# Gated linear attention in float32: q kept as one unpadded tile, with score and state products per head parity in quadrant tiles of TensorE

**Profile.** One profiled execution on the slowest core, in us unless ns is written; L12 is line 12 of the kernel. 1 busy time (PEld: TensorE's weight loads), 2 busy tenths in 40 slices (PEclk: granted clock), 3 DMA queues, 4 the chain that ended last, 5 costly groups with the idle time before them and its releaser, 6 DMA issues.

```text
span 1137.3 us, 20586 instructions
## 1 busy us (share of the span) xinstructions
PE 1052.4 (93%) x7928; PEld 877.6 (77%) x7928; DVE 679.1 (60%) x1235; ACT 441.4 (39%) x738; POOL 109.3 (10%) x115
## 2 busy tenths in 40 slices
PE   6888888888888899799999999999999999999997
PEld 4677676767676777688888888888888888888886
DVE  6787878687878787753553543643633734634524
ACT  3455454545455554431341331431522511512511
POOL 3221212121212222000000000000000000000000
PEclk8999999999999999999999999999999999999999
DMA  7580202020202021700000000000000000000000
GB/s 265 230 264 10 80 0 87 0 88 0 88 0 88 0 70 35 307 1 1 1 19 1 1 18 0 0 18 0 0 18 0 18 0 0 18 0 0 19 1 20
DMA packets 16949, 50.22 MB, mean 44 GB/s; under 512 B 1745, under 2 KB 10385, under 8 KB 16145
## 3 DMA queue, kind: packets, MB, share of 16 engines
q1 hardware_dynamic: 16912, 49.72, 12.5%
HBM read 45.52 MB, written 15.73 MB: 54 GB/s over the span
## 4 chain that ended last, share of the span: by engine, by line
PE 77%; DVE 12%; issue 5%; ACT 4%; SPq 1%; DMA 1%; DVEq 1%; POOL 0%; ACTq 0%; POOLq 0%
PE ps L639 51%; PE ps L401 10%; PE ps L717 5%; PE ps L453 3%; DVE q L1008 2%; PE ps L520 2%; PE ps L509 1%; DVE q L993 1%; ACT og L821 1%; DVE x_lo L983 1%; DVE rounded L1150 1%; DVE og L1102 1%; DVE small L1103 1%; PE ps L537 1%; ACT decay L775 1%
## 5 line engine op out<-in xcount | busy, mean ns | idle before, releaser
L925 ACT ACTIVATE hf<-ps,scales 128x512 f32<-128x512 f32 x128 | 88.0, 688 | 342.3 <-PE ps L639 342.2
L639 PE MATMUL ps<-ha_hi,wh1r 128*128 128x512 f32 x512 | 200.0, 391 | 0.0
L639 PE MATMUL ps<-ha_lo,wh1r 128*128 128x512 f32 x512 | 199.3, 389 | 0.0
L639 PE MATMUL ps<-hb_lo,wh2r 128*128 128x512 f32 x512 | 199.2, 389 | 0.0
L639 PE MATMUL ps<-hb_hi,wh2r 128*128 128x512 f32 x512 | 199.2, 389 | 0.0
L1263 DVE CAST ha_hi<-hf 128x512 fp32r<-128x512 f32 x64 | 27.4, 428 | 158.2 <-ACT hf L925 158.2
L639 PEld LDWEIGHTS ps<-ha_hi,wh1r 128*128 128x128 f32 x512 | 96.1, 188 | 22.7 <-issue 1.9
L639 PEld LDWEIGHTS ps<-hb_hi,wh2r 128*128 128x128 f32 x512 | 96.1, 188 | 20.0
L639 PEld LDWEIGHTS ps<-hb_lo,wh2r 128*128 128x128 f32 x512 | 96.1, 188 | 20.0
L639 PEld LDWEIGHTS ps<-ha_lo,wh1r 128*128 128x128 f32 x512 | 96.1, 188 | 19.5
L1263 DVE CAST hb_hi<-hf 128x512 fp32r<-128x512 f32 x64 | 31.9, 499 | 126.8 <-ACT hf L925 126.8
(11 more groups left out here) (138 smaller groups left out, 1869.3 us busy)
## 6 DMA issues: line engine op xcount, KB each, us to landing
stage<-dw SPq DMA_DIRECT2D x32, 352.0 KB, 3.3
dw<-in_wh SPq DMA_DIRECT2D x2, 4096.0 KB, 27.6
xs<-in_xT SPq DMA_DIRECT2D x8, 512.0 KB, 3.9
xtok<-in_x SPq DMA_DIRECT2D x8, 512.0 KB, 3.8
wh1r<-dw SPq DMA_DIRECT2D x1, 4096.0 KB, 14.6
wh2r<-dw SPq DMA_DIRECT2D x1, 4096.0 KB, 15.1
out<-x SPq DMA_DIRECT2D x7, 512.0 KB, 2.9
dw<-in_w SPq DMA_DIRECT2D x1, 3072.0 KB, 14.1
```

Source lines behind the costliest of these rows:

```text
L639: last = nc.tensor.matmul(dst, as_is(w[:, c, m * P:(m + 1) * P]), as_is(half[:, c, :]), start=c == 0 and half is h_hi, stop=c == n - 1 and ...
L925: nc.scalar.activation(hf[:, m % 2, :], ps[:, m % 4, :], ACT.Gelu, scale=scales[:, layer + 1, m:m + 1]).then_inc(gelu_done, 1)
```

**Old kernel.**

- median of three executions: 1137.91 us (1134.68 to 1145.01)
- profiled execution, its own time: 1139.21 us
- span in the trace: 1137.3 us
- TensorE (PE) busy: 1052.4 us, 93%
- VectorE (DVE) busy: 679.1 us, 60%
- ScalarE (ACT) busy: 441.4 us, 39%
- GpSimd (POOL) busy: 109.3 us, 10%

**Task.**

```python
def _gla_scan(q, k, v, g):
    S0 = jnp.zeros((q.shape[-1], v.shape[-1]), q.dtype)
    def step(S, inp):
        qt, kt, vt, gt = inp
        S = jnp.exp(gt)[:, None] * S + kt[:, None] * vt[None, :]
        return (S, qt @ S)
    return jax.lax.scan(step, S0, (q, k, v, g))[1]
...
q = (x @ Wq).reshape(b, t, H, HK).transpose(0, 2, 1, 3) * scale     # k and v alike
gl = x @ gk_w1 @ gk_w2 + gk_b
g = jax.nn.log_sigmoid(gl) / GATE_NORM
o = jax.vmap(jax.vmap(_gla_scan))(q, k, v, g)
o = o * jax.lax.rsqrt(jnp.mean(o * o, axis=-1, keepdims=True) + EPS) * rms_w
o = o.reshape(b, t, DV) * jax.nn.silu(x @ Wg)
return o @ Wo
...
x = _layernorm(x + _L0_attn_ref(x, ...), axis=-1)
x = _layernorm(x + _L0_ffn_ref(x, ...), axis=-1)   # 256 -> 1024 (gated) -> 1024 -> 1024 -> 256
```

**Patch.**

`q2` loses its parity dimension and its zeros: it holds q for both heads in the 128 partitions, and each VectorE step on it is one instruction over 128 partitions where two over 64 stood. The level products and the products with the state become one product per parity over 64 rows, each level with one bank per parity (3 and 4 for level 0, 6 and 7 for all others), so level l+1 waits for the copy of level l. `att` is laid out parity first. The heads' outputs go to `bank_o[h % 2]` for a pair of batches at a time, so square, gate product and sum are two instructions over 1024 columns per tile in place of four over 512. The orders of TensorE, VectorE and ScalarE are changed around this, and `rounded` gets two buffers.

```diff
@@ -93,7 +93,7 @@
         bank_x = 3
         bank_o = [4, 5]
         bank_s = [6, 7]
-        bank_lev = [bank_x] + [bank_s[l % 2] for l in range(LEVELS - 1)]
+        bank_lev = [(bank_x, bank_o[0])] + [tuple(bank_s)] * (LEVELS - 1)
         pair_1 = [0, 2, 6]
 
 
@@ -143,8 +143,8 @@
 
         ex = a_("ex", [P, G, C])
         tot = a_("tot", [P, G, C])
-        q2 = a_("q2", [P, G, 2, C])
-        att = a_("att", [P, G, 2, SUB])
+        q2 = a_("q2", [P, G, C])
+        att = a_("att", [P, 2, G, SUB])
         state = a_("state", [P, NSUB, G, HV])
         vg = a_("vg", [P, 2 * B * DV])
         v = vg[:, 0:B * DV].rearrange("p (b n) -> p b n", b=B)
...
@@ -313,6 +315,13 @@
         def pair(rows, i):
             return rows.rearrange("p (h b) c -> p h b c", h=HP)[:, :, 2 * i:2 * i + 2, :]
 
+        def by_parity(rows):
+            return rows.rearrange("p (h r n) -> p r h n", r=2, n=HV)
+
+        def rrms_at(b, h):
+            at = (b // 2) * 2 * H + (h % 2) * H + (b % 2) * HP + h // 2
+            return rrms[:, at:at + 1]
+
         def g_vg(t, j):
             return t * NG + (7 + j)
 
...
@@ -434,24 +439,27 @@
                      wa_hi[:, c, off:off + DV], wa_lo[:, c, off:off + DV]) for c in range(KC)])
                 last.then_inc(g_done, 1)
 
-            def level(t, l):
+            def level(t, l, first):
 
 
                 s = 1 << l
-                pe.wait_ge(q_ready, t * NQ + HP + l)
+                wait_alone(pe, q_ready, t * NQ + HP + l)
                 if l == 0:
-                    pe.wait_ge(g_out, t * NG + 7)
+                    wait_alone(pe, g_out, t * NG + 7)
+                    if not first:
+                        wait_alone(pe, o_free, t * 2)
                 else:
-                    pe.wait_ge(k_ready, t * LEVELS + l)
-                    if l < 3:
-                        pe.wait_ge(diag_out, t + 1)
+                    wait_alone(pe, k_ready, t * LEVELS + l)
+                    if l == 1:
+                        wait_alone(pe, diag_out, t + 1)
                     else:
-                        pe.wait_ge(lev_out, t * LEVELS + l - 1)
+                        wait_alone(pe, lev_out, t * LEVELS + l)
                 for g in range(G):
                     for c in range(NSUB):
-                        right = q2[:, g, :, sub(c)].rearrange("p h (n s) -> p h n s", s=2 * s)[:, :, :, s:2 * s]
-                        last = nc.tensor.matmul(ps[sub(c), bank_lev[l], g * SUB:(g + 1) * SUB], k[:, g, sub(c)],
-                                                right, start=True, stop=True)
+                        for par in range(2):
+                            right = q2[head(par), g, sub(c)].rearrange("p (n s) -> p n s", s=2 * s)[:, :, s:2 * s]
+                            last = nc.tensor.matmul(ps[sub(c), bank_lev[l][par], g * (SUB // 2):(g + 1) * (SUB // 2)],
+                                                    k[head(par), g, sub(c)], right, start=True, stop=True)
                 last.then_inc(lev_done, 1)
 
             def diag(t, first):
@@ -487,39 +495,51 @@
                     for h in range(H)]).then_inc(wo_done, 1)
 
             def transpose_k(t, hp):
-                pe.wait_ge(lev_out, t * LEVELS + LEVELS - 1 + hp)
+                pe.wait_ge(lev_out, t * LEVELS + LEVELS)
                 pe.wait_ge(k_ready, t * LEVELS + LEVELS)
                 for b in range(B):
                     g = hp * B + b
-                    last = nc.tensor.transpose(ps[:, bank_s[1 - hp], b * P:(b + 1) * P], k[:, g, :], ident)
+                    last = nc.tensor.transpose(ps[:, bank_s[hp], b * P:(b + 1) * P], k[:, g, :], ident)
                 last.then_inc(kt_done, 1)
 
+            def o_cols(b, h):
+                at = (b % 2) * (H // 2) * HV + (h // 2) * HV
+                return bank_o[h % 2], slice(at, at + HV)
+
             def attend_own(t, b, first):
 
-                wait_alone(pe, lev_out, t * LEVELS + LEVELS)
-                if b < 2:
+                if b == 0:
+                    wait_alone(pe, lev_out, t * LEVELS + LEVELS)
                     wait_alone(pe, g_out, g_vg(t, 4))
                     if not first:
-                        wait_alone(pe, y_out, t * B - 1 + b)
-                else:
-                    wait_alone(pe, o_out, t * B + b - 1)
+                        wait_alone(pe, y_out, t * B)
+                elif b == 2:
+                    wait_alone(pe, o_free, t * 2 + 1)
                 for h in range(H):
                     g, par = (h // 2) * B + b, h % 2
+                    bank, cols = o_cols(b, h)
                     for c in range(NSUB):
-                        nc.tensor.matmul(ps[sub(c), bank_o[b % 2], h * HV:(h + 1) * HV],
-                                         att[sub(c), g, par, :], v[sub(c), b, h * HV:(h + 1) * HV],
-                                         start=h == 0, stop=False, skip_group_check=True)
+                        last = nc.tensor.matmul(ps[sub(c), bank, cols], att[sub(c), par, g, :],
+                                                v[sub(c), b, h * HV:(h + 1) * HV], start=b % 2 == 0 and h < 2,
+                                                stop=False, skip_group_check=True)
+                if b % 2:
+                    last.then_inc(own_done, 1)
 
             def attend_state(t, b):
 
-                pe.wait_ge(q_ready, t * NQ + NQ)
-                pe.wait_ge(st_mid, t * B + b + 1)
-                for h in range(H):
-                    g, par = (h // 2) * B + b, h % 2
+                wait_alone(pe, q_ready, t * NQ + NQ)
+                wait_alone(pe, own_done, t * 2 + b // 2 + 1)
+                wait_alone(pe, st_mid, t * B + b + 1)
+                for hp in range(HP):
+                    g = hp * B + b
                     for c in range(NSUB):
-                        last = nc.tensor.matmul(ps[sub(c), bank_o[b % 2], h * HV:(h + 1) * HV], q2[:, g, par, sub(c)],
-                                                state[:, c, g, :], start=False, stop=True, skip_group_check=True)
-                last.then_inc(o_done, 1)
+                        for par in range(2):
+                            bank, cols = o_cols(b, 2 * hp + par)
+                            last = nc.tensor.matmul(ps[sub(c), bank, cols], q2[head(par), g, sub(c)],
+                                                    state[head(par), c, g, :], start=False, stop=True,
+                                                    skip_group_check=True)
+                if b % 2:
+                    last.then_inc(o_done, 1)
 
             def new_state(t, half):
 
@@ -552,43 +572,43 @@
                     pe.wait_ge(w_split, 2)
                     pe.wait_ge(consts_in, 5 * 16)
                 token_group(t, 0)
-                level(t, 0)
+                level(t, 0, first)
                 diag(t, first)
                 token_group(t, 1)
-                level(t, 1)
                 token_group(t, 2)
+                level(t, 1, first)
                 token_group(t, 3)
-                level(t, 2)
                 token_group(t, 4)
+                level(t, 2, first)
                 token_group(t, 5)
+                token_group(t, 6)
                 if not first:
                     transpose_o(t - 1, 0)
-                level(t, 3)
-                token_group(t, 6)
+                level(t, 3, first)
                 token_group(t, 7)
                 if not first:
                     project_o(t - 1, 0)
                     transpose_o(t - 1, 1)
-                level(t, 4)
+                level(t, 4, first)
+                if not first:
+                    project_o(t - 1, 1)
+                    transpose_o(t - 1, 2)
                 if not last:
                     pe.wait_ge(x_split, t + 2)
                     nxt(0)
-                if not first:
-                    project_o(t - 1, 1)
-                    transpose_o(t - 1, 2)
-                level(t, 5)
+                level(t, 5, first)
+                if not first:
+                    project_o(t - 1, 2)
+                    transpose_o(t - 1, 3)
                 if not last:
                     nxt(1)
                     nxt(2)
-                if not first:
-                    project_o(t - 1, 2)
-                    transpose_o(t - 1, 3)
                 transpose_k(t, 0)
+                transpose_k(t, 1)
+                if not first:
+                    project_o(t - 1, 3)
                 if not last:
                     nxt(3)
-                transpose_k(t, 1)
-                if not first:
-                    project_o(t - 1, 3)
                 attend_own(t, 0, first)
                 attend_own(t, 1, first)
                 new_state(t, 0)
@@ -598,11 +618,11 @@
                 attend_state(t, 1)
                 if not last:
                     nxt(5)
+                new_state(t, 1)
                 attend_own(t, 2, first)
-                new_state(t, 1)
+                attend_own(t, 3, first)
                 if not last:
```

(165 more changed lines are left out.)

**Forecast.** TensorE and VectorE, neither full, wait for each other in turn; about 4 us idle and 1.4 us busy time less 1 us for pairs make 4.4 us a tile, 35 us in all, giving 1103 us, range 1086 to 1127.

**Outcome.** Change in run time: -3.8%.

The kernel after takes 1095.86 us (median; 1095.04 to 1096.96) against 1138.74 us beside it: the ratio is 0.9619, 95% interval 0.9574 to 0.9665, so it is faster by 3.8%, some 43 us. The range of the forecast held it; the forecast point was 7 us higher.

The account below looks back on a forecast made before the run.

Parts of the forecast that it names:

- What bounds the attention half: Attention half, 58 us a tile: neither TensorE (busy 48.8 us) nor VectorE (45.4 us) is full; they wait for each other in turn.
- VectorE was to lose about 7 us a tile: VectorE's q multiplications: half their time goes, about 7 us a tile with level 0's, nearly all between TensorE's waits.
- One premise behind it: VectorE's q multiplications: a 128-partition instruction should last as long as a 64-partition one over the same columns.
- Level products at no cost: TensorE's level products: twice as many instructions of half the width, 1.3 us a level as before, costing nothing more.
- The feared serial narrow products: Level products: narrow products in separate quadrants do not overlap, levels last 2.6 us each, giving 1165 us; slower had chance 0.05.
- State products, 1.4 us a tile: TensorE's products with the state: fall from 19.7 us towards 12.5 us as quadrant products, 1.4 us a tile.
- Idle time: TensorE's waits on VectorE in a tile: of some 9 us idle about 4 goes, before 1 us is given back for pairs.
- one for the pairs of batches: Tile's end, ahead of level 0: outputs leaving by pairs add about 1.5 us latency; the sum deducts 1 us a tile.
- TensorE's busy time: TensorE in an attention tile: 1.4 us of busy time goes, from the state products.
- The count of tiles: Attention half: the saving of 4.4 us a tile is taken over eight tiles, 35 us in all.

**Why the prediction held: VectorE's q work was on TensorE's path, and the clock, which it left out, made the gain larger.**

- **What bounds the attention half** was said to be both engines, waiting for each other in turn, 58 us a tile. This held: all of TensorE's idle time that the profile gives a releaser for in three tiles before, 27.2 us, ended on VectorE instructions. The main cause of the measured outcome is the one that was named first, fewer VectorE multiplications of q: the kernel before with only half of these multiplications (the odd heads' left out) took 1095.8 us, the kernel with the whole change 1095.9 us, and the changed kernel with the multiplications cut in two again took 1142.0 us, as long as the kernel before (ratio 1.003, interval 0.9996 to 1.006). By inner tiles, which lost 44.6 us in all, 33.4 us come back with the cut and 11.2 us are the other parts'; the cut kernel's first tile, 10.3 us longer than before, offsets these, and why it is longer stays open.
- **VectorE was to lose about 7 us a tile**; it lost 6.7 (45.4 to 38.7 us by the stretches of one tile). One premise behind it failed: a multiplication over 128 partitions was to last as long as one over 64. For levels 1 to 5 it lasts 1450 ns on average against 879 ns, so these saved 1.6 us a tile (26.4 us in three tiles against 21.7) and not 4.4. The reason is not the partition count: at level 0 the 128-partition instruction takes 694 ns, as the 64-partition ones do at best, and the long ones overlap GpSimd's multiplication of k (see the last section). The sum came out near by luck, as terms that the prediction did not have moved the other way: level 0's two instructions of 1298 ns became one of 694 ns (1.9 us saved for the 1.3 of a half), the split of the next x, which ran for 1899 ns, runs for 1209 ns in its new place, and gate products and sums by pairs take 4.8 us a tile for 5.5.
- **Level products at no cost**: held. 384 quadrant instructions of 32 columns a tile take 6.8 us, where 192 of 64 columns took 7.7 us. The feared serial narrow products, at 2.6 us a level, did not come: a level's 64 instructions take 1.1 us.
- **State products, 1.4 us a tile**: 1.5 us (11.8 us in three tiles before, 7.2 after).
- **Idle time**: four of nine microseconds were to go, less one for the pairs of batches, net 3; 3.9 went. The four were not worked out from the rows. What the pairs cost shows as the 1.5 us wait ahead of level 0, for the gate product that frees its second bank; it stands where a wait of 2.2 us for q stood.
- **The step that was mis-sized is TensorE's busy time.** The prediction counted 1.4 us a tile there, and 4.1 us went. It priced all of TensorE's work by its durations and left its clock out. In the kernel before, each inner tile had two stretches at half clock (the level of 1.2 GHz), as the granted clock by stretch shows (one tile from 249.83 to 278 us, then the inside of its two slow stretches; columns time, PE, PEld, DVE, ACT, POOL, clock, DMA share, GB/s):

```profile
249.83:254.00 4.17, 2.82 (x35) 2.51 (x36) 3.35 (x3) 0.73 (x3) 0.92 (x2) 0.68 0.00 0
...
262.00:266.00 4.00, 3.83 (x44) 3.31 (x45) 3.96 (x6) 1.74 (x3) 1.74 (x1) 1.00 0.00 0
...
270.00:274.00 4.00, 2.39 (x8) 2.00 (x9) 3.49 (x4) 0.46 (x1) 0.40 (x1) 0.73 0.00 0
274.00:278.00 4.00, 3.28 (x46) 2.98 (x45) 1.98 (x5) 1.89 (x3) 0.62 (x1) 0.84 0.00 0
...
251.50:254.50 3.00, 3.00 (x34) 2.60 (x31) 2.33 (x2) 0.00 (x0) 1.29 (x1) 0.50 0.00 0
272.00:275.00 3.00, 3.00 (x12) 2.68 (x11) 1.49 (x3) 0.60 (x1) 0.00 (x0) 0.50 0.00 0
```

- The first lies right behind TensorE's wait of 2.5 us for the copy of the diagonal scores, the second right behind its wait of 2.4 us for the split of x. A level's 32 instructions take 1.86 us in the first and 1.15 us at full clock. From the timeline before (start, duration):

```profile
251.18 1.86 PE L453 MATMUL ps<-q,k 128*64 128x64 f32 x32 [2.48 <-DVE att L1036]
...
271.61 0.61 PE L412 MATMUL ps<-x_hi,gk_a 128*128 128x512 f32 x1 [2.38 <-DVE x_lo L983]
...
314.74 1.15 PE L453 MATMUL ps<-q,k 128*64 128x64 f32 x32
```

- The changed kernel has no such stretch in its inner tiles (1.00 throughout), and its longest wait there is 1.5 us. But one wait's length does not decide the clock. With only half of the multiplications in the kernel before, TensorE still waited 2.38 us for the split of x in each of six tiles (80 to 400 us); the half clock followed in three of them and not in the other three. One of each:

```profile
249.26:253.26 4.00, 4.00 (x52) 3.65 (x52) 2.27 (x6) 1.49 (x3) 0.00 (x0) 1.00 0.00 0
...
351.00:354.00 3.00, 3.00 (x10) 2.61 (x11) 1.02 (x2) 0.60 (x1) 0.00 (x0) 0.50 0.00 0
```

- In that kernel TensorE's other waits in a tile were 1.2 us or less, before up to 2.5 us. Which idle time brings the clock down was not isolated. That the clock is worth time was tested apart: matmuls whose results nobody reads, put into these two waits of the kernel before, brought its clock from 0.94 to 0.98 and its time from 1142.8 to 1128.3 us (ratio 0.988, interval 0.986 to 0.990). So about a third of the change's 43 us can be had by raising the clock alone. The Trainium skill, TensorE: Matmul & The Clock Gate, section "What's actually happening", says that the throttled state is the default and activity releases it; the run with the added matmuls, where more activity went with a granted clock of 0.98 for 0.94, agrees.
- **The count of tiles** erred the other way and hid that: the sum took eight tiles at 4.4 us, 35 us in all. Measured are six intervals between tiles at 7.4 us on average (8.0 in the steady ones), and the first interval and the last tile each lost time, 2.4 and 0.8 us. Two wrong factors gave 35 us for the 43 measured; that they offset each other in part is luck.
- **TensorE's new order** was not given a price of its own. In the kernel before it takes 1142 us to 1115.9 us by itself (ratio 0.977), by putting token groups and output projections where TensorE waited; yet on top of the halved multiplications it adds nothing (1095.8 us without it, 1095.1 us with it). The two remove in part the same waits, that for the diagonal copy first, and the half clock with them. In the changed kernel the order is needed all the same: with TensorE's order put back alone it took 1165.5 us, since VectorE's order was changed to fit. And what the order gives in the old structure (26 us) the new structure takes back in the total as long as the multiplications are not merged, 1142.0 us. Which of its parts takes it, beside the longer first tile, the one pair of level banks, the outputs by pairs, or VectorE's and ScalarE's orders, was not tried apart.

**What to carry to other kernels.**

Where two engines with fixed orders alternate, price a saving by the waits of one that end on the other, and not by busy shares: VectorE was busy for 60% of the span, and with half of its q multiplications left out it had 7.7 us less work a tile and the tile took 6.8 us less. Savings that end the same waits do not add up, so try each alone before paying for both: here reordering alone gave 2.3%, halved multiplications 4.1%, both 4.1%. A wait of TensorE costs more than its length when the granted clock falls behind it, which it did behind the same wait of 2.4 us in some tiles and not in others; look at the clock column by stretch before costing one, and price a matmul by the clock it had.

**What the runs showed of the hardware that was not expected.**

A VectorE instruction with two SBUF operands lasts up to 2.5 times as long when GpSimd multiplies at the same time: 1.74 us at 331.14 us in the kernel after, against 0.69 us for one of the same shape with no GpSimd instruction beside it. At most levels both wait for the end of the same level products. From the timeline after (start, duration; the second VectorE instruction comes late, behind another one):

```profile
285.50 1.16 POOL L1379 TENSOR_TENSOR k<-k,tot 128x512 f32<-128x512 f32 x1 [3.16 <-PE ps L461]
285.62 1.59 DVE L1017 TENSOR_TENSOR q<-q,tot 128x512 f32<-128x512 f32 x1 [0.78 <-PE ps L461]
...
289.98 1.11 POOL L1379 TENSOR_TENSOR k<-k,tot 128x512 f32<-128x512 f32 x1 [3.31 <-PE ps L461]
...
290.67 0.98 DVE L1017 TENSOR_TENSOR q<-q,tot 128x512 f32<-128x512 f32 x1
```

GpSimd's ends at 286.66 and 291.09 us, and VectorE's 0.55 and 0.56 us behind that, whether it had begun 1.04 or 0.42 us before GpSimd's end. It thus looks as if VectorE stood still until GpSimd was done and then ran. An instruction of VectorE with one operand in PSUM (`ogt_lo`) runs from 290.06 to 290.75 us, wholly beside the second one of GpSimd, and lasts its usual 0.69 us. The Trainium skill, SBUF — State Buffer, section "Who interferes with whom", says that a VectorE instruction with two SBUF inputs contends with a GpSimd instruction that reads SBUF, while one with at most one SBUF input, outside its two-port performance modes, does not, and that issue order decides who blocks; these rows agree with it. In the kernel before, only one of a level's two half instructions was caught (at 311.22 us two of them took 2.43 us, at 318.54 us, with GpSimd's long over, 1.38 us), while the merged one was caught at every level from 1 to 5 (977 ns is the shortest), which fits that merging saved less than half. Two savings on VectorE that nobody planned look the same way: level 0's two instructions took 2.61 us at 305.19 us, beside GpSimd's from 305.22 us, and the merged one is all but over when GpSimd's begins (327.09 and 326.99 us); the split of the next x took 1.90 us across the end of a multiplication of GpSimd and now runs clear of it in 1.21 us. No run here moved GpSimd's work away, so what this overlap costs the whole kernel stays open.
